# Who forms the low parts of the normed input in two attention phases

## The diff under test

In both attentions the subtraction that forms the low parts moves from VectorE's moves to GpSimd's program, in step 8, behind GpSimd's multiply of head 7's probabilities. It waits for ScalarE as before and counts up the same semaphore.

```diff
-    SELF_AT = {"xb": 2, "root": 3, "stats": 3, "apply": 6}
+    SELF_AT = {"xb": 2, "root": 3, "stats": 3, "apply": 6, "low": 8}
...
-    CROSS_AT = {"xb": 1, "root": 4, "stats": 4, "apply": 6}
+    CROSS_AT = {"xb": 1, "root": 4, "stats": 4, "apply": 6, "low": 8}
...
                             nc.gpsimd.tensor_tensor(prob[:, h % 4, :, :], prob[:, h % 4, :, :],
                                                     rsums[:, h, :].unsqueeze(2).to_broadcast([P, TC, T]),
                                                     ALU.mult).then_inc(prob_ready, 1)
+                        if n == AT["low"] and "front" in parts:
+                            for i in range(2):
+                                pool.wait_ge(emptied["act"], units.emptied(k + 1, f"lnT{i}"))
+                                high, low = [x[:, 2 * i:2 * i + 2, :] for x in ln_parts]
+                                nc.gpsimd.tensor_tensor(low, lnT[:, 2 * i:2 * i + 2, :], high, ALU.subtract).then_inc(ln_split, 1)
...
-                    if name in ("v0", "v1"):
+                    if name in ("v0", "v1", "lnT0", "lnT1"):
                         return
...
-                    if name[:-1] == "lnT":
-                        dve.wait_ge(emptied["act"], units.emptied(k + 1, name))
-                        high, low = [x[:, 2 * i:2 * i + 2, :] for x in ln_parts]
-                        nc.vector.tensor_tensor(low, lnT[:, 2 * i:2 * i + 2, :], high, ALU.subtract).then_inc(ln_split, 1)
-                    elif name[:-1] == "encT":
+                    if name[:-1] == "encT":
```

## The program it belongs to

```python
ln_out = layernorm(hidden_states, ln1_s, ln1_b)
qkv = ln_out @ w_qkv + b_qkv
q, k, v = jnp.split(qkv, 3, axis=-1)
ctx = merge_heads(attention(split_heads(q), split_heads(k), split_heads(v), ltor_mask))
x = hidden_states + ctx @ w_ao + b_ao
ln_out = layernorm(x, ln2_s, ln2_b)
q = ln_out @ w_q + b_q
kv = encoder_states @ w_kv + b_kv
k, v = jnp.split(kv, 2, axis=-1)
ctx = merge_heads(attention(split_heads(q), split_heads(k), split_heads(v), cross_mask))
x = x + ctx @ w_co + b_co
```

## Baseline

| | before |
|---|---|
| median of 3 runs | 4190.3 us |
| the profiled execution's own time | 4188.12 us |
| its span | 4186.3 us |
| TensorE matmuls busy | 3717.9 us (89%) |
| VectorE busy | 2995.5 us (72%) |
| ScalarE busy | 2059.3 us (49%) |
| GpSimd busy | 1732.2 us (41%) |
| self attention, one sample, 386.00 to 429.10 us: TensorE, VectorE, ScalarE, GpSimd busy | 40.36, 34.14, 32.04, 19.56 us of 43.10 |
| cross attention, one sample, 1127.00 to 1173.00 us: the same | 42.71, 38.16, 34.53, 19.81 us of 46.00 |

### Profiler output for the unedited kernel

The page is one execution under the profiler, slowest core; times in us unless marked ns, Lnnn a source line. Parts: engine busy times, 40 slices in busy tenths (PEclk is TensorE's granted clock), DMA queues, the critical chain, the costliest instruction groups (busy, mean ns, idle before and its releaser), DMA issues. The chain is left out here.

```text
span 4186.3 us, 71343 instructions
## 1 busy us (share of the span) xinstructions
PE 3717.9 (89%) x21636; PEld 2881.0 (69%) x21636; DVE 2995.5 (72%) x6732; ACT 2059.3 (49%) x5384; POOL 1732.2 (41%) x1210
## 2 busy tenths in 40 slices
PE   5999999589999986999999678999999999999976
PEld 4877777477777765999999555666666666666633
DVE  5777777488888865655655258878787878788872
ACT  5777777477777765545554312333333333333322
POOL 2444444144444440000000136666666666666652
PEclk9999999799999998999999899999999999999988
DMA  3444443344444433001001201000000000000000
GB/s 112 106 105 105 105 110 95 114 116 115 120 126 112 115 93 118 30 30 45 30 30 35 106 14 29 23 23 24 23 22 20 23 24 24 24 24 24 23 18 15
DMA packets 146612, 256.58 MB, mean 61 GB/s; under 512 B 27185, under 2 KB 32049, under 8 KB 145425
## 3 DMA queue, kind: packets, MB, share of 16 engines
q1 hardware_dynamic: 146448, 254.49, 22.1%
HBM read 107.62 MB, written 33.55 MB: 34 GB/s over the span
## 5 line engine op out<-in xcount | busy, mean ns | idle before, releaser
L1204 POOL TENSOR_TENSOR c_S<-c_S,c_rT 128x1024 f32<-128x1024 f32 x256 | 558.0, 2180 | 459.4 <-DVE c_S L1482 418.3
L1482 DVE TENSOR_TENSOR_SCAN c_S<-c_wT,c_s,c_vb 128x256 f32<-128x256 f32 x1024 | 708.7, 734 | 45.0 <-issue 2.7
L1477 DVE TENSOR_TENSOR c_vb<-c_kT,c_vb 128x512 f32<-128x512 f32 x512 | 352.1, 688 | 286.9 <-PE c_vb L1648 255.6
L351 POOL TENSOR_TENSOR x_prob<-x_prob,x_rsums 128x512 f32<-128x512 f32 x256 | 269.5, 1055 | 429.5 <-DVE x_rsums L513 429.5
L351 POOL TENSOR_TENSOR s_prob<-s_prob,s_rsums 128x512 f32<-128x512 f32 x256 | 269.3, 1055 | 415.7 <-DVE s_rsums L513 415.7
L1648 PE MATMUL c_vb<-c_vhl,c_spread 128*128 128x512 f32 x512 | 300.3, 596 | 73.8 <-DVE c_S L1482 60.6
L407 ACT ACTIVATE s_prob<-s_t,s_tmin 128x256 f32<-128x256 f32 x512 | 256.4, 502 | 183.6 <-DVE s_tmin L506 182.3
L407 ACT ACTIVATE x_prob<-x_t,x_tmin 128x256 f32<-128x256 f32 x512 | 256.2, 501 | 181.6 <-DVE x_tmin L506 180.9
L865 PE MATMUL b_ps<-b_ln_high,b_w_high 128*128 128x256 f32 x1024 | 290.8, 284 | 15.0 <-DVE b_ln_low L807 15.0
L866 PE MATMUL b_ps<-b_ln_low,b_w_high 128*128 128x256 f32 x1024 | 290.7, 284 | 0.0
L867 PE MATMUL b_ps<-b_ln_high,b_w_low 128*128 128x256 f32 x1024 | 290.6, 284 | 0.0
(11 more groups left out here) (266 smaller groups left out, 10632.4 us busy)
## 6 DMA issues: line engine op xcount, KB each, us to landing
s_stack<-s_parts_qk SPq DMA_DIRECT2D x384, 128.0 KB, 2.4
x_stack<-x_parts_qk SPq DMA_DIRECT2D x384, 128.0 KB, 2.4
s_x_in<-in_x SPq DMA_DIRECT2D x16, 512.0 KB, 3.5
s_xb<-in_x SPq DMA_DIRECT2D x16, 512.0 KB, 4.0
x<-s_x_out SPq DMA_DIRECT2D x16, 512.0 KB, 4.7
x_enc<-in_ctx SPq DMA_DIRECT2D x16, 512.0 KB, 4.4
x_x_in<-x SPq DMA_DIRECT2D x16, 512.0 KB, 3.7
x_xb<-x SPq DMA_DIRECT2D x16, 512.0 KB, 4.2
```

Of the source, the lines that this page charges most:

```text
L351: nc.gpsimd.tensor_tensor(prob[:, h % 4, :, :], prob[:, h % 4, :, :], rsums[:, h, :].unsqueeze(2).to_broadcast([P, TC, T]), ALU.mult).then ...
L1204: nc.gpsimd.tensor_tensor(S[:, n % 4, :, 0:T], S[:, n % 4, :, 0:T], rT[:, par, :, :], ALU.mult).then_inc(z_ready, 1)
L1477: nc.vector.tensor_tensor(pair(vb, i), pair(kT[:, par, :, :], i), pair(vb, i), ALU.mult)
L1482: op = nc.vector.tensor_tensor_scan(S[:, n % 4, c, 1:T + 1], wT[:, par, c, :], vb[:, c, :], s0[:, par, c, n:n + 1], ALU.mult, ALU.add)
```

## On the chip

The edit cost 0.56% of the run time.

The changed kernel takes 4219.2 us (median of 5 runs, 4213.6 to 4221.6), 1.0056 times the kernel before, with an interval of 1.0043 to 1.0068: slower by about 24 us. By the two medians alone, 4219.2 and 4190.3 us, it would be 29 us; that median of before rests on few runs. Its profiled execution took 4219.22 us with a span of 4217.4 us. One of the ten executions of the first experiment's kernel was slow, 4732.9 us at a granted clock of 0.761 instead of about 0.95, and stands in no median and no ratio here.

The account below looks back on a forecast made before the run. TensorE was taken to set the pace in both attentions, through q0, the first reader of the low parts. 4190 + 3 (self) + 8 (cross) - 2 (VectorE's relief) = 4199 us, range 4183 to 4209 us.

Parts of the forecast that it names:

- The duration of GpSimd's subtraction: Both attentions: GpSimd takes 1.04 us for a low part, as for its multiply, about 2.1 us for both.
- The self attention's delay: Ahead of q0: GpSimd has the low parts 0.2 us after TensorE wants them; 16 samples give +3 us.
- The cross attention's delay: Ahead of q0, already waiting for the last low part: q0 starts 0.5 us later; 16 samples give +8 us.
- That TensorE sets the pace: Both attentions: TensorE sets the pace where the change acts, q0 standing ahead of every later product and the next sample's scores.
- What VectorE's relief gives back: VectorE loses 1.8 to 2 us of work a sample, but TensorE waits for little of it: 2 us off in all.
- the strongest way to the other side: Cross attention: earlier scores of heads 9 and 10 shorten the chain by 1.5 us a sample; 4177 us; no separate chance given.
- That head 8's multiply is not delayed: GpSimd's queue: this multiply is asked for after GpSimd is free again, so the probabilities are not delayed.
- The base: Whole kernel: the time before the change, to which the terms are added, taken as 4190 us.

Follow-up runs that it names:

- the first experiment: GpSimd forms both low parts ahead of head 7's multiply instead of behind it, against the changed kernel; 4204.0 us, 1.0018 times the kernel before.

## Looking back

### Why the prediction was wrong

It said 4199 us, 9 us above the 4190 us of before, with a range of 4183 to 4209 us; the kernel took 4219 us. The main cause of the slowdown was named and is right: TensorE stands idle ahead of q0, the first product that reads the low parts, because GpSimd has them ready later than VectorE had. That idle time went from none to 0.50 us in the self attention and from 0.47 to 1.36 us in the cross attention, and samples went from 44.63 to 45.34 us and from 46.08 to 46.94 us. 16 x (0.71 + 0.86) us is 25 us, and the measured ratio of 1.0056 is 24 us. What failed was the size: how long GpSimd takes for the low parts. With GpSimd forming the low parts ahead of head 7's multiply instead of behind it, the self attention's idle time and its whole loss were gone (44.65 us a sample), and the kernel took 4204 us.

**The duration of GpSimd's subtraction (the step that failed).** The prediction took 1.04 us, from "its only tensor operation of this size", the multiply of the probabilities, and 2.1 us for both parts. They took 2.51 to 2.52 us in a row, 1.28 us by the mean of one. The multiply's second operand is one number per row of 256, broadcast; the subtraction's second operand is full. With a broadcast operand put into the subtraction it took 1.04 us and the cross sample became 0.42 us shorter, and with two full operands a multiply took 1.28 us too. Nearer rows stood in the profile of the kernel before: the addition of a row of 512 numbers to `xb`, in the same phases, 2.39 us for twice the size, and in the last phase two full operands at 2.18 us (the state times r) and 2.36 us (z times the gate), also for twice the size.

```profile
L1204 POOL TENSOR_TENSOR c_S<-c_S,c_rT 128x1024 f32<-128x1024 f32 x256 | 558.0, 2180 | 459.4 <-DVE c_S L1482 418.3 <-ACT c_S L1358 41.0
...
L345 POOL TENSOR_TENSOR x_xb<-x_xb,x_row_out 128x1024 f32<-128x1024 f32 x16 | 38.3, 2394 | 0.0
...
L1184 POOL TENSOR_TENSOR c_b<-c_b,c_g2T 128x1024 f32<-128x1024 f32 x16 | 37.8, 2360 | 20.3 <-ACT c_b L1270 15.8 <-ACTq L1349 4.4
```

They give 1.1 to 1.2 us for one part, still short of 1.28 us, and a range for the sum instead of one number. The error of 0.2 us looks small, but it counts twice in a sample, in 32 samples: (2.51 - 2.1) x 32 = 13 us, most of the 20 us between 4199 and 4219 us. With 2.5 us for both, the working of the prediction gives q0 a delay of 0.5 us in the self and 0.9 us in the cross attention, and the timelines show 0.58 and 0.89 us. The other terms of the 20 us are the base (4 us), the relief (2 us) and a remainder in the self attention (2 us); they are told below.

The Trainium skill, in "GPSIMD Engine Reference", section 3.1, has 4497 ns for an addition of 2048 fp32 numbers per partition on GpSimd and 2293 ns on VectorE, and puts GpSimd's 2.6 cycles an element down to its two inputs, which take turns at the read port. VectorE's figure is what this trace has for its subtraction of 2048 numbers, 2.29 us; GpSimd's would give, as an estimate from that page, 1.12 us for 512, and the trace has 1.28 us for it. That a broadcast operand makes it faster would fit that if such an operand is read less often, which no run here shows; what is shown is only the difference, 1.28 against 1.04 us.

**The self attention's delay (failed, by the same term).** 0.2 us a sample was said, 3 us in all; the sample grew by 0.71 us, of which q0's delay is 0.58 us. Of the remaining 0.13 us only the place is known. From the third sample's q0 to the last one's, over 13 samples, TensorE waited longer for ScalarE's copies out of PSUM before it transposed probabilities, by 0.14 us a sample (first row before, second row after: total us, times, longest):

```profile
PE s_ps_t L605 <- ACT s_probT L417: 30.7, 32, 1.2
...
PE s_ps_t L606 <- ACT s_probT L422: 32.5, 32, 1.2
```

Why it did is open. The lead of the low parts over q0, 0.8 us before, was rightly read; the operations were longer.

**The cross attention's delay (right in kind, short in size).** 0.5 us a sample was said, 8 us in all; it was 0.86 us. GpSimd stays in a row of multiply, first part, second part, and ScalarE, which was what VectorE waited for, no longer counts: the second high part is there 0.4 us before GpSimd comes to it.

**That TensorE sets the pace (right of q0, not of TensorE's busy time).** The prediction said that TensorE sets the pace in both attentions, with q0 ahead of all that follows. q0's delay did pass into the sample almost whole, 0.89 into 0.86 us. But in the cross attention the sample did not grow or shrink with TensorE's busy time. These are two neighbouring samples of the kernel before and two of the changed one, from q0 to q0 (stretch, length, busy time of each engine and its instructions, granted clock, DMA share, GB/s):

```profile
1175.60:1221.60 46.00, 41.38 (x320) 34.80 (x320) 38.02 (x124) 34.56 (x103) 19.86 (x18) 1.00 0.46 120
1221.60:1267.70 46.10, 42.80 (x320) 36.34 (x320) 38.14 (x124) 34.62 (x103) 19.88 (x18) 0.96 0.46 119
...
1148.90:1195.80 46.90, 41.34 (x321) 34.78 (x321) 36.36 (x121) 34.51 (x103) 22.28 (x21) 1.00 0.45 117
1195.80:1242.70 46.90, 42.53 (x320) 36.12 (x320) 36.42 (x121) 34.47 (x103) 22.26 (x21) 0.96 0.46 117
```

TensorE was busy for 1.2 to 1.4 us less where it was granted 1.00 of full speed (2.4 GHz) than where it was granted 0.96 in the mean, and the samples were as long. In the self attention the granted clock was 0.95 in both kernels. So the clock is not what made the samples of the changed kernel longer.

**What VectorE's relief gives back (too high).** 2 us in all were taken off. In the self attention nothing came of it: with the low parts early enough and VectorE relieved, the sample takes 44.65 us, before 44.63. VectorE only waits longer for the next scores, 1.16 us. In the cross attention q0 lost 0.89 us and the sample 0.86, although VectorE began the scores of head 9 0.16 us ahead of the start of head 7's multiply, at 1145.31, where before it began them 2.54 us behind that start, at 1126.87:

```profile
1129.41 0.69 DVE L502 SCALAR_TENSOR_TENSOR x_ps_s<-x_ps_s,x_mask 128x512 f32<-128x512 f32 x1
...
1145.15 0.68 DVE L503 SCALAR_TENSOR_TENSOR x_ps_s<-x_ps_s,x_mask 128x512 f32<-128x512 f32 x1
```

With the low parts left out altogether behind the first sample, a self sample was 0.11 us shorter than before, a cross sample 0.21 us and the whole kernel 0.15% faster, so what the prediction called the strongest way to the other side, a gain of 1.5 us a cross sample in the chain of scores, was not there.

**That head 8's multiply is not delayed (right in its outcome, its reason missed, and without weight).** The prediction said that this multiply is asked for only after GpSimd is free again. The reciprocal sums that it needs were ready at 440.63 and 1148.40 us, and GpSimd came free at 440.81 and 1148.82, so it was held up by 0.2 and 0.4 us:

```profile
440.47 0.16 DVE L514 RECIPROCAL s_rsums<-s_psums 128x2 f32<-128x2 f32 x1
...
440.77 1.04 POOL L351 TENSOR_TENSOR s_prob<-s_prob,s_rsums 128x512 f32<-128x512 f32 x1
...
1148.23 0.17 DVE L514 RECIPROCAL x_rsums<-x_psums 128x2 f32<-128x2 f32 x1 [1.51 <-ACT x_prob L412]
...
1148.78 1.04 POOL L351 TENSOR_TENSOR x_prob<-x_prob,x_rsums 128x512 f32<-128x512 f32 x1
```

It still began sooner behind head 7's multiply than before: 3.48 us in the self and 3.47 us in the cross attention, where the kernel before has 3.84 and 4.28 us (433.97 and 1131.15 us in its timeline). With the low parts formed first, both multiplies came later still, and a self sample lost nothing by it.

**The base (4 us low).** The prediction added its terms to 4190.3 us, the median of 3 runs of the kernel before; over 19 runs it is 4194.7 us.

### What to carry to other kernels

When work moves to another engine, take its duration from a row with the same kinds of operands (full or broadcast) and not only of the same size, and multiply the error that this leaves by how often it is passed before you set the range. Ask first what reads the result and how much lead that reader has: here the lead was 0.8 us in one phase and less than nothing in the other, and only the slower engine's last result counted, while the relieved engine was not waited for. If the slower engine must have the work, its place in the queue counts beside its speed: ahead of a multiply that nobody was waiting for yet, the same subtraction cost 0.18% of the time instead of 0.56%.

### What the runs showed of the hardware

In the attentions GpSimd's tensor operation on 128 x 512 fp32 numbers had a duration by its operands: 1.04 us with a broadcast second operand, 1.20 us (half of 2.39) with a repeated row, 1.26 to 1.30 us with the two full operands of the low part. The multiply with the broadcast operand was not always so short: in each attention of the changed kernel 15 of 256 took 1.26 to 1.27 us, all of them while VectorE scaled the next input. Full operands do not have one figure, though: in the last phase the state times r took 2.18 us for 128 x 1024, 1.09 us for this size, and z times the gate 2.36 us. What sets these apart was not tried. In the kernel before, VectorE's subtraction took 0.69 us alone, but 1.16 to 1.27 us where GpSimd's multiply ran beside it, and the multiply kept its 1.04 us. That agrees with the Trainium skill, "SBUF — State Buffer", section "Who interferes with whom", by which a VectorE instruction with two SBUF inputs contends with a GpSimd instruction that reads SBUF. VectorE's scores step, which has only one input in SBUF, took 0.70 us beside GpSimd's subtraction as without it.
